# Routed rows gathered by quarters and turned in 32x32 blocks on VectorE

## The diff under test

The table of rows in DRAM is read as rows of 256, four to a token. The index list of a tile comes four times, once for each band of 32 partitions, and GpSimd makes `4 x token + band` of it. Four gathers of 128 quarter rows fill `xq`, in which band a holds quarter a of all 128 tokens. One VectorE transpose in blocks of 32x32 turns that into `xT`, and ScalarE and VectorE read `xT` in permuted order for `x_hi` and `x_lo`, now in one instruction each and before the Silu and the up product of the tile ahead. A chunk of the contraction then holds 32 elements of each quarter of H, and the gate and up weights of the routed experts are laid out on the host in the same order. The eight squares of TensorE and the PSUM tiles `tx` are gone. The indices for the adds (`idx_s`) are loaded by a transfer of their own in place of a copy on GpSimd. In the two first stages some semaphores are merged into one; no instruction of theirs changes otherwise.

```diff
 
 
 
+
     (xn_d, out, table, w_all) = io
     starts, experts, fresh, runs, kinds = plan
+    xn_q = xn_d.rearrange("t (a c) -> (t a) c", a=4)
     NB = T * K // P + E
...
             return ctx.enter_context(nc.semaphore(name))
 
         stage = [sb(f"stage{i}", [P, WC]) for i in range(NCH)]
-        xraw = [sb(f"xraw{i}", [P, H]) for i in range(2)]
-        idx_g = [sb(f"idx_g{i}", [P, 2], I32) for i in range(2)]
+        xq = [sb(f"xq{i}", [P, 4, H // 4]) for i in range(2)]
+        xT = sb("xT", [P, H])
+        quads = [sb(f"quads{i}", [P, 4, 2], I32) for i in range(2)]
+        idx_q = [sb(f"idx_q{i}", [P, 4], I32) for i in range(2)]
+        quarter = sb("quarter", [P, 1])
         ident = sb("eident", [P, P])
         idx_s = [sb(f"idx_s{i}", [P, 2], I32) for i in range(2)]
         w_hi = [sb(f"w_hi{q}", [P, WC], F32R) for q in range(NCH)]
...
                     sp.dma_start(stage[q][:], w_all[bass.ds(e * NCH + q, 1)]
                                  .rearrange("a p c -> (a p) c")).then_inc(staged[q], 16)
 
-            def slots_of(t, q, i):
-                first = value_of(sp, starts, t + 2, PAD)
-                sp.wait_ge(idx_copied, t + 1)
-                sp.wait_ge(gathered[q], i * 16 + 16)
-                sp.dma_start(idx_g[q][:], table[bass.ds(first, P)]).then_inc(idx_loaded[q], 16)
+            def load_quads(t, q):
+                first = value_of(sp, starts, t, PAD)
+                for a in range(4):
+                    sp.dma_start(quads[q][32 * a:32 * a + 32],
+                                 table[bass.ds(first, P)].rearrange("(g j) w -> j g w", g=4))\
+                        .then_inc(quads_loaded[q], 16)
 
             def tile(t, q, i):
-                slots_of(t, q, i)
+                sp.wait_ge(quads_made, t + 1)
+                load_quads(t + 2, q)
                 with sp.If(value_of(sp, fresh, t + 1, 1) > 0):
                     load(t + 1, (4, 5))
                 with sp.Else():
...
                     load(t + 2, (0, 1, 2, 3))
                 with sp.Else():
                     sp.sem_inc(sp_passed, 1)
+                first = value_of(sp, starts, t, PAD)
+                wait_past(sp, added, (t - 1) * 16)
+                sp.dma_start(idx_s[q][:], table[bass.ds(first, P)]).then_inc(idx_loaded[q], 16)
                 sp.sem_inc(sp_passed, 1)
 
             for q in range(2):
-                first = value_of(sp, starts, q, PAD)
-                sp.dma_start(idx_g[q][:], table[bass.ds(first, P)]).then_inc(idx_loaded[q], 16)
+                load_quads(q, q)
             e = value_of(sp, experts, 0, E - 1)
             for q in range(NCH):
                 sp.dma_start(stage[q][:], w_all[bass.ds(e * NCH + q, 1)].rearrange("a p c -> (a p) c"))\
                     .then_inc(staged[q], 16)
-            with sp.Fori(0, NB // 2) as i:
...
-            def gather(t, q, half):
-                wait_apart(pool, pool_passed, idx_loaded[q], half * 16 + 32)
-                wait_apart(pool, pool_passed, tx_done, t * 2 + 2)
-                g.indirect_dma_start(out=xraw[q][:], out_offset=None, in_=xn_d,
-                                     in_offset=bass.IndirectOffsetOnAxis(ap=idx_g[q][:, 0:1], axis=0))\
-                    .then_inc(gathered[q], 16)
-
-            def add(t, q):
+            def gather(t, q, half, begun=True):
+
+
+                wait_apart(pool, pool_passed, quads_loaded[q], half * 64 + 64)
+                if begun:
+                    wait_apart(pool, pool_passed, gathered[q], half * 64)
+                g.tensor_scalar(idx_q[q][:], quads[q][:, :, 0], 4.0, quarter[:, 0:1], ALU.mult, ALU.add)\
+                    .then_inc(quads_made, 1)
+                if begun:
+                    wait_apart(pool, pool_passed, turned, t - 1)
+                wait_apart(pool, pool_passed, quads_made, t + 1)
+                for n in range(4):
+                    g.indirect_dma_start(out=xq[q][:, n], out_offset=None, in_=xn_q,
+                                         in_offset=bass.IndirectOffsetOnAxis(ap=idx_q[q][:, n:n + 1], axis=0))\
+                        .then_inc(gathered[q], 16)
+
+            def add(t, q, half):
                 wait_apart(pool, pool_passed, y_ready, t * 2 + 2)
                 wait_past(pool, added, t * 16, pool_passed)
+                wait_apart(pool, pool_passed, idx_loaded[q], half * 16 + 16)
                 g.indirect_dma_start(out=out, out_offset=bass.IndirectOffsetOnAxis(ap=idx_s[q][:, 0:1], axis=0),
                                      in_=y[q][:], in_offset=None, compute_op=ALU.add).then_inc(added, 16)
 
-            def copied(t, q, half):
-                wait_apart(pool, pool_passed, idx_loaded[q], half * 16 + 16)
-                wait_past(pool, added, (t - 1) * 16, pool_passed)
-                g.tensor_copy(idx_s[q][:], idx_g[q][:]).then_inc(idx_copied, 1)
-
             def tile(t, q, half):
-                copied(t, q, half)
-                wait_apart(pool, pool_passed, idx_copied, t + 1)
...
-                    add(t - 1, 1 - q)
+                    add(t - 1, 1 - q, half - 1 + q)
 
             g.memset(ident[:], 0.0).then_inc(ident_made, 1)
             pool.wait_ge(ident_made, 1)
             g.affine_select(out=ident[:], in_=ident[:], compare_op=ALU.not_equal, fill=1.0, base=0,
                             pattern=[[-1, P]], channel_multiplier=1).then_inc(ident_made, 1)
+            for n in range(4):
+                pool.wait_ge(ident_made, 2 + n)
+                g.memset(quarter[32 * n:32 * n + 32], float(n)).then_inc(ident_made, 1)
+            pool.wait_ge(ident_made, 6)
             for q in range(2):
-                pool.wait_ge(idx_loaded[q], 16)
-                g.indirect_dma_start(out=xraw[q][:], out_offset=None, in_=xn_d,
-                                     in_offset=bass.IndirectOffsetOnAxis(ap=idx_g[q][:, 0:1], axis=0))\
-                    .then_inc(gathered[q], 16)
+                gather(q, q, 0, False)
             for q in range(2):
                 tile(q, q, 0)
             with pool.Fori(1, NB // 2) as i:
...
                 act.wait_ge(staged[q], run * 16 + 16)
                 a.activation(w_hi[q][:], stage[q][:], ACT.Copy).then_inc(split_hi[q // 2], 1)
 
-            def x_high(t, q, h):
-                act.wait_ge(tx_done, t * 2 + h + 1)
-                a.activation(x_hi[q][:, 4 * h:4 * h + 4], tx[h][:], ACT.Copy).then_inc(xh_ready, 1)
+            def x_high(t, q):
+                act.wait_ge(turned, t + 1)
+                a.activation(x_hi[q][:].rearrange("p b (g j) -> p b g j", g=4),
+                             xT[:].rearrange("p (g b j) -> p b g j", g=4, b=KH), ACT.Copy).then_inc(xh_ready, 1)
 
             def a_high(t):
                 act.wait_ge(ta_done, t + 1)
+                x_high(t + 1, 1 - q)
                 act.wait_ge(gate_done, t + 1)
                 wait_past(act, av_ready, t)
                 a.activation(sg[:], pg[:], ACT.Silu).then_inc(sg_ready, 1)
...
                         high(run, k)
                 with act.Else():
                     act.sem_inc(act_passed, 1)
-                for h in range(2):
-                    x_high(t + 1, 1 - q, h)
                 with act.If(value_of(act, fresh, t + 1, 1) > 0):
                     run = value_of(act, runs, t + 1, E)
                     act.wait_ge(up_done, t + 1)
...
                     low(run, k)
                 wait_apart(dve, dve_passed, split_lo[qs[0] // 2], run * 2 + 2)
 
-            def x_low(t, q, h):
-                dve.wait_ge(xh_ready, t * 2 + h + 1)
-                v.tensor_tensor(x_lo[q][:, 4 * h:4 * h + 4], tx[h][:], x_hi[q][:, 4 * h:4 * h + 4], ALU.subtract)\
-                    .then_inc(xl_ready, 1)
+            def turn_rows(t, q, half):
+                dve.wait_ge(gathered[q], half * 64 + 64)
+                wait_past(dve, xh_ready, t)
+                v.transpose(xT[:], xq[q][:].rearrange("p g c -> p (g c)")).then_inc(turned, 1)
+
+            def x_low(t, q):
+                dve.wait_ge(xh_ready, t + 1)
+                v.tensor_tensor(x_lo[q][:].rearrange("p b (g j) -> p b g j", g=4),
+                                xT[:].rearrange("p (g b j) -> p b g j", g=4, b=KH),
+                                x_hi[q][:].rearrange("p b (g j) -> p b g j", g=4), ALU.subtract).then_inc(xl_ready, 1)
 
             def a_low(t):
...
                 dve.sem_inc(down_weights, 1)
 
             def tile(t, q):
+                half = (t - q) // 2
                 begun = not (isinstance(t, int) and t == 0)
                 if begun:
                     begin(t)
+                turn_rows(t + 1, 1 - q, half + q)
+                x_low(t + 1, 1 - q)
                 with dve.If(value_of(dve, fresh, t + 1, 1) > 0):
                     lows(t + 1, (0, 1))
                 with dve.Else():
...
                 dve.wait_ge(up_done, t + 1)
                 wait_past(dve, ta_done, t)
                 v.tensor_tensor(av[:], pu[:], sg[:], ALU.mult).then_inc(av_ready, 1)
```

(117 more changed lines are left out.)

## The computation

```python
xs = jnp.repeat(x, K, axis=0)[sort_idx]                 # T*K = 65,536 rows of H = 1024
gate = jax.lax.ragged_dot(xs, w_gate, group_sizes)      # w_gate, w_up: (32, 1024, 512)
up = jax.lax.ragged_dot(xs, w_up, group_sizes)
down = jax.lax.ragged_dot(jax.nn.silu(gate) * up, w_down, group_sizes)   # w_down: (32, 512, 1024)
routed = (down[unsort].reshape(T, K, H) * tkw[..., None]).sum(axis=1)
```

## Where the time went without the edit

| | |
|---|---|
| time, median of 3 runs | 12,450.64 us (12,445.89 to 12,455.12) |
| profiled execution: its time, its span | 12,448.83 us, 12,447.2 us |
| PE busy over the span | 12,206.7 us (98%) |
| VectorE, ScalarE, GpSimd busy | 4,337.0 us (35%), 2,407.3 us (19%), 2,569.8 us (21%) |
| PE busy in 3,040 to 6,000 us | 2,960.00 of 2,960 us, granted clock 1.00 |
| PE busy in 6,000 to 9,000 us | 2,999.05 of 3,000 us, granted clock 1.00 |
| PE busy in 9,000 to 12,380 us | 3,363.91 of 3,380 us, granted clock 1.00 |
| share of the chain that ended last: PE; its line of `tx` | 74%; 4% |
| `DVE av` (128x512): count, mean of one | 528, 692 ns |
| `PE pg` L66 and `PE tx`: count | 4,224 and 4,232 |

### One profiled run, no edit

How to read it: one execution, slowest core, us unless ns; L and a number is a source line. 1 busy time by engine, 2 the same in 40 slices (tenths; PEclk the granted TensorE clock), 3 DMA queues, 4 the chain that set the end, 5 groups by cost and what they waited for, 6 DMA issues and landing times.

```text
span 12447.2 us, 204853 instructions
## 1 busy us (share of the span) xinstructions
PE 12206.7 (98%) x57480; PEld 10040.4 (81%) x57481; DVE 4337.0 (35%) x6781; ACT 2407.3 (19%) x3571; POOL 2569.8 (21%) x2640
## 2 busy tenths in 40 slices
PE   8999799998999999999999999999999999999998
PEld 7888577776888888888888888888887888888887
DVE  5666655553222222232322232232324323222222
ACT  2212333331111111111211121111213112111111
POOL 2555432221111111111111111111111111111111
PEclk9999799999999999999999999999999999999999
DMA  4333222222233323333323243232335324223222
GB/s 157 133 133 131 83 91 90 90 90 92 60 79 73 65 59 79 80 99 61 100 59 79 59 119 61 60 100 59 99 93 157 86 59 120 59 59 79 60 59 52
DMA packets 368487, 1065.67 MB, mean 86 GB/s; under 512 B 130451, under 2 KB 130643, under 8 KB 345273
## 3 DMA queue, kind: packets, MB, share of 16 engines
q0 software_dynamic: 187168, 622.44, 23.4%
q1 hardware_dynamic: 181144, 441.09, 9.8%
HBM read 611.89 MB, written 451.44 MB: 85 GB/s over the span
## 4 chain that ended last, share of the span: by engine, by line
PE 74%; DMA 1%; DVE 0%; issue 0%; ACT 0%; DVEq 0%; SPq 0%; ACTq 0%; POOL 0%; POOLq 0%
PE pg L66 8%; PE pg L68 8%; PE pd L68 8%; PE pg L67 8%; PE pd L67 8%; PE pd L66 8%; PE pu L68 8%; PE pu L67 8%; PE pu L66 8%; PE tx L1925 4%; PE ta L1950 2%; DMA stage<-in_w_all 1%; DVE w_lo L1844 0%; ACT w_hi L1778 0%; DVEq L1583 0%
## 5 line engine op out<-in xcount | busy, mean ns | idle before, releaser
L1893 DVE TENSOR_TENSOR av<-pu,sg 128x512 f32<-128x512 f32 x528 | 365.3, 692 | 4507.6 <-PE pu L68 4485.9
L66 PE MATMUL pg<-w_hi,x_hi 128*128 128x512 f32 x4224 | 1702.2, 403 | 11.9 <-DVEq L1889 10.6
L66 PE MATMUL pd<-w_hi,a_hi 128*128 128x512 f32 x4224 | 1689.3, 400 | 7.7 <-DVEq L1879 7.7
L68 PE MATMUL pg<-w_hi,x_lo 128*128 128x512 f32 x4224 | 1653.8, 392 | 0.0
L68 PE MATMUL pd<-w_hi,a_lo 128*128 128x512 f32 x4224 | 1652.2, 391 | 0.0
L67 PE MATMUL pd<-w_lo,a_hi 128*128 128x512 f32 x4224 | 1648.8, 390 | 0.0
L67 PE MATMUL pg<-w_lo,x_hi 128*128 128x512 f32 x4224 | 1647.1, 390 | 0.0
L68 PE MATMUL pu<-w_hi,x_lo 128*128 128x512 f32 x4224 | 1645.1, 389 | 0.0
L66 PE MATMUL pu<-w_hi,x_hi 128*128 128x512 f32 x4224 | 1643.1, 389 | 0.0
L67 PE MATMUL pu<-w_lo,x_hi 128*128 128x512 f32 x4224 | 1643.1, 389 | 0.0
L1733 POOL DMA_INDIRECT out_rows<-y,idx_s x528 | 842.3, 1595 | 3664.3 <-DVE y L1867 3564.9
(11 more groups left out here) (294 smaller groups left out, 15457.4 us busy)
## 6 DMA issues: line engine op xcount, KB each, us to landing
stage<-in_w_all SPq DMA_DIRECT2D x174, 1024.0 KB, 8.0
xt<-in_x SPq DMA_DIRECT2D x64, 512.0 KB, 4.5
xn_rows<-xn SPq DMA_DIRECT2D x64, 512.0 KB, 2.6
xn_turned<-sx_hi SPq DMA_DIRECT2D x64, 512.0 KB
xn_turned<-sx_lo SPq DMA_DIRECT2D x64, 512.0 KB
out_rows<-bases SPq DMA_DIRECT2D x64, 512.0 KB, 3.3
tx_hi<-xn_turned POOLq DMA_DIRECT2D x64, 512.0 KB, 4.0
tx_lo<-xn_turned POOLq DMA_DIRECT2D x64, 512.0 KB, 4.7
```

Source lines behind the costliest of these rows:

```text
L66: m(dst, hi, whi[:, cols], start=begin, stop=False)
L68: return m(dst, lo, whi[:, cols], start=False, stop=end)
L1893: v.tensor_tensor(av[:], pu[:], sg[:], ALU.mult).then_inc(av_ready, 1)
```

## A guess before measuring

The prediction took TensorE, busy without gaps in the expert stage, as the bound. From 12,450 us it took 459 for the squares and added 20 for changes of expert: 12,011, given as 12,010 us, range 11,965 to 12,075.

## Timing with the edit

The edit saved 3.7% of the run time.

The changed kernel takes 11,990.81 us (11,987.93 to 11,994.11, four runs) against 12,448.26 us of the kernel before in the same runs: ratio 0.9632, 95% interval 0.962 to 0.9644, 457 us less. The profiled execution spans 11,992.5 us against 12,447.2.

The account below looks back on a forecast made before the run.

Parts of the forecast that it names:

- The main cause: Expert stage: TensorE sets the end; taking its eight squares per tile off the path saves 459 us over 528 tiles.
- The size of the squares: Between last up and first down product: eight squares take 0.87 us a tile, 459 us over 528 tiles.
- The loss at changes of expert: Where an expert changes, VectorE is already late; 31 changes may give back 0 to 50 us, taken as 20.
- That the added work hides: Every tile: VectorE's 1.4 us turn fits its 9.0 us idle; four gathers, 17 us at most, come over a tile ahead.
- The strongest way to the other side: Late index loads and gathers make TensorE wait 1.5 us every tile: 12,783 us; chance of slower by over 0.2%: 0.04.
- The two terms that were too small: Gain of 459 us from the squares off TensorE, and loss of 20 us at changes of expert.

## Review

### Why the prediction was right, and where its terms were off

The prediction said 12,010 us, from 11,965 to 12,075; the kernel takes 11,990.81 us.

**The main cause** was the one forecast: TensorE sets the length of a tile, and the eight 128x128 squares that turned a tile's rows stood on its path. With nothing but these squares put back into the changed kernel it took 12,457.63 us, the time of the kernel before within the interval (ratio 1.0005, 0.9996 to 1.0015); with the squares taken out of the kernel before and its rows used as gathered, it took 11,985.47 us. Neither the other order of copy and subtraction nor the new way of the indices has a share in the gain that these runs can tell.

**The size of the squares** was taken as 0.87 us a tile from the chain of work that ended last, 459 us in all. It was 0.923 us a tile, 486 us. The chain's piece holds the squares alone; the rest lies in products that ran slower with squares about. From start to start the squares took 0.79 us. The 24 products of down took 5.54 us behind squares and 5.445 behind products, and 5.54 again when the squares were put back; gate took 0.02 us more with squares in the tile than without, which no run explains. The page before had a sign of it: the high product of down had a mean of 400 ns, where that of up, which never follows squares, had 389; after the change both have 389. The Trainium skill ("TensorE: Matmul & The Clock Gate", Part 4: PE-mode transpose) gives about 275 ns for a 128x128 transpose of bf16 in one kernel, and about 390 ns for one in isolation. The float32 records here show 272 ns each, but they overlap, so that the eight move the next start by 0.79 us and cost 0.92 with what follows. The granted clock was 1.00 in the ordinary tiles before and after and plays no part in the gain.

**The loss at changes of expert** was put at 20 us, 0 to 50, because VectorE would be late with its added work ahead of the weight split. It was 37 us (53.6 against 16.5), and the cause named is only a part of it: the shorter tile was left out. With the squares out of the kernel before and VectorE's work left as it was, 42.9 us were lost, which puts 26 of the 37 us down to the shorter tile and 11 to what the change adds. With the squares put back into the changed kernel, 34.3 us were lost, which puts 18 down to what the change adds and 19 to the shorter tile. So both have a share; how large each is depends on the order in which they are taken, and four executions of the changed kernel lie up to 6 us apart.

Nor do the changes of expert lose alike. The prediction counted 31; the stage loads 168 pieces of weights, six to a change, so there are 28, and all the loss falls at four places where two or three of them follow closely. At one of these, with three changes, the kernel before lost 2.3 us, with the squares left out 8.8, with the squares put back into the changed kernel 14.7, and the changed kernel 17.6. There, in the changed kernel, the index loads stood behind weight loads, VectorE waited 7.6 us for the rows, and TensorE stood for 10.0 us. So most of what the change adds to the loss is at this place. Sending the index loads from ScalarE's queue made the kernel 115 us slower, so how much of it is the order of the loads and how much VectorE's longer work was not separated.

The prediction also named waits alone. In the changed kernel TensorE stands for 41.3 us of the stage; behind its wait of 10.0 us the granted clock was 0.50 for a while, and a product took 0.43 us in place of 0.23. There are six stretches of this kind, in which TensorE worked for some 23 us, so the lower clock makes about 12 us more, by an estimate.

**That the added work hides** held. The turn took 1.245 us (1.4 had been estimated), and done twice in every tile it cost 10 us in place of 659. The Trainium skill ("Vector Engine (DVE) Microarchitecture Reference", section 3.8, The reshape front-end and per-opcode configuration) says that the 32x32 turn keeps up one element per cycle and lane. The trace does not show the cycle, but it fits: the turn of 1,024 elements a lane takes 1,245 ns beside 1,225 ns for the subtraction of as many. The four gathers were issued in 0.96 us each (median), not more than a tile ahead of their use, as the prediction had it, but within one: the first starts 14.5 us and the last is through 9.5 us ahead of the turn (medians), and a tile is 16.8 us. That sufficed in all but eight tiles, where VectorE waited 25.6 us for rows in all.

**The strongest way to the other side**, rows so late that TensorE waits in every tile, did not come about, but its mechanism exists: with the index loads sent about 8 us later, rows were late 44 times for 204 us, TensorE waited behind them in 22 places, and the kernel lost 115 us. It struck at changes of expert, not in every tile.

The two terms that were too small, 27 us of gain and 17 us of loss, have opposite signs; with 5 us at the end of the kernel and 1 at the beginning of the stage they make the 455 us between the spans. That the forecast came within 20 us is in part luck, as 17 us of error on one side took away most of the 27 on the other.

### What to carry to other kernels

When TensorE is busy without gaps, as it was here, a turn of rows on it costs its distance between starts in full, and what it does to the products behind it besides: take the length of a period with and without it, not the piece in the chain. If the order inside a contraction is free, both factors can be laid out in the order that turns of 32x32 blocks leave, and another engine with idle time does the turn unseen. A shorter period then shows the jobs that come once in many periods and have not become shorter: look at those for what a gain gives back, above all where two or three of them follow closely, and count the products at the lower clock behind a wait together with the wait.

### What the runs showed that was not expected

Eight 128x128 float32 squares make the 24 products behind them slower by 0.10 us in all (5.54 against 5.445 us), nearly all of it in the first one (0.31 us to the next start in place of 0.23). A gather of 128 rows of 1 KB takes GpSimd as long to issue (957 ns, median) as one of 128 rows of 4 KB (998 ns), so its time does not go by their bytes here; as both have 128 rows, whether it goes by gathers or by rows is not shown. And moving four small loads a tile from a queue in which they at times stand behind weight loads to one in which they go out about 8 us later made the kernel 115 us slower. Of 18 groups of changes of expert, 14 cost the kernel nothing, before and after: the loss is where changes follow closely.
